# Retention layer and FP4 feed-forward: the steps of the second LayerNorm's chain at three other places, and another order of the last four tiles

**Profiler page.** The page is one execution under the profiler, slowest core; times in us unless marked ns, Lnnn a source line. Parts: engine busy times, 40 slices in busy tenths (PEclk is TensorE's granted clock), DMA queues, the critical chain, the costliest instruction groups (busy, mean ns, idle before and its releaser), DMA issues.

```text
span 630.0 us, 13834 instructions
## 1 busy us (share of the span) xinstructions
PE 585.7 (93%) x4304; PEld 499.9 (79%) x4304; DVE 538.0 (85%) x1309; ACT 336.6 (53%) x836; POOL 228.6 (36%) x260
## 2 busy tenths in 40 slices
PE   6999999999999999999998696979999999999944
PEld 3788888787878788888887575868999999888844
DVE  6577788889888988988898757878999999999986
ACT  3346666676767576766666553424453544445332
POOL 2111123343434343343433205445455445444430
PEclk9999999999999999999999989789999999999997
DMA  7510111011001101110110000000010100000011
GB/s 202 195 51 10 51 52 34 20 50 50 24 26 50 43 11 46 50 42 8 50 33 18 9 10 1 0 2 0 1 35 2 34 17 18 18 18 29 6 34 67
DMA packets 24967, 22.30 MB, mean 35 GB/s; under 512 B 2010, under 2 KB 21859, under 8 KB 24931
## 3 DMA queue, kind: packets, MB, share of 16 engines
q1 hardware_dynamic: 24114, 20.27, 10.6%
q10 hardware_dynamic: 816, 1.57, 0.9%
HBM read 17.63 MB, written 4.20 MB: 35 GB/s over the span
## 4 chain that ended last, share of the span: by engine, by line
DVE 36%; issue 22%; PE 20%; ACT 12%; POOL 6%; DMA 2%; DVEq 1%; ACTq 0%; POOLq 0%
PE wide_banks L1241 9%; ACT shared L437 5%; DVE shared L809 4%; DVE shared L1018 4%; DVE shared L804 4%; PE mixed L1304 3%; POOL shared L1209 3%; DVE h_amax L789 3%; POOL shared L1214 2%; ACT shared L452 2%; PE upd_y L1241 2%; PE mixed L1297 2%; ACT squares L429 2%; DVE stats L643 1%; DVE resid L639 1%
## 5 line engine op out<-in xcount | busy, mean ns | idle before, releaser
L1214 POOL TENSOR_TENSOR shared<-shared,h_scale 128x704 f32<-128x704 bf16 x32 | 44.4, 1388 | 91.6 <-DVE shared L809 83.7
L408 ACT ACTIVATE shared<-shared 128x704 bf16<-128x704 f32 x32 | 25.3, 792 | 91.5 <-POOL shared L1209 91.5
L437 ACT ACTIVATE shared<-opened,rstd 128x64 f32<-128x64 f32 x256 | 64.7, 335 | 13.4 <-DVE rstd L722 13.1
L1241 PE MATMUL wide_banks<-wgu_hi,xq_hi 128*128 128x512 f32 (+1 forms) x192 | 62.7, 409 | 8.4 <-DVE xq_lo L1010 8.4
L1241 PE MATMUL wide_banks<-win_hi,x_hi 128*128 128x512 f32 x192 | 68.5, 438 | 2.0 <-DVE win_lo L886 1.6
L1304 PEld LDWEIGHTS mixed<-shared 128*128 128x128 f32 x512 | 62.0, 192 | 2.8
L1209 POOL TENSOR_TENSOR shared<-shared,h_inv 128x704 f32<-128x704 f32 x32 | 44.5, 1391 | 46.3 <-DVE h_inv L800 46.3
L1304 PE MATMUL mixed<-shared 128*128 128x64 f32 x512 | 60.6, 271 | 0.0
L1241 PE MATMUL wide_banks<-win_lo,x_hi 128*128 128x512 f32 x192 | 60.5, 396 | 0.0
L1241 PE MATMUL wide_banks<-win_hi,x_lo 128*128 128x512 f32 x192 | 60.4, 396 | 0.0
L1165 POOL TENSOR_TENSOR x_lo<-xf,x_hi 128x256 fp32r<-128x256 f32 x32 | 23.3, 727 | 100.2 <-ACT x_hi L389 50.2
(11 more groups left out here) (146 smaller groups left out, 1491.0 us busy)
## 6 DMA issues: line engine op xcount, KB each, us to landing
xf<-in_x_feat SPq DMA_DIRECT2D x32, 128.0 KB, 2.2
tab<-in_tables SPq DMA_DIRECT2D x16, 256.0 KB, 2.7
xt<-in_x_tok SPq DMA_DIRECT2D x32, 128.0 KB, 2.1
out<-x SPq DMA_DIRECT2D x32, 128.0 KB, 1.7
x<-in_w_in ACTq DMA_DIRECT2D x3, 512.0 KB, 5.9
w<-in_w_gu SPq DMA_DIRECT2D x1, 1408.0 KB, 7.9
w<-in_w_down SPq DMA_DIRECT2D x1, 704.0 KB, 9.1
wgu_lo<-pow_dram SPq DMA_DIRECT2D x1, 576.0 KB, 4.5
```

Of the source, the lines that this page charges most:

```text
L408: act.activation(h_size[:, b], h_unit[:, b], ACT.Abs, scale=SIZE_BY).then_inc(h_fp4["rounder_ready"], 1)
L437: last = act.activation(gated[:, b, cols], opened[:, b, cols], ACT.Copy, scale=rstd[:, b, 1 + k:2 + k])
L1214: pool.tensor_tensor(over_blocks(hq[:, b]), over_blocks(h_steps[:, b]), spread(h_fp4["scale"][:, b]), ALU.mult).then_inc(h_fp4["ready"], 1)
L1241: last = pe.matmul(dst, lhs, rhs, start=k == 0, stop=k == len(parts) - 1)
```

**Starting point.**

- median of 3 runs: 630.76 us (629.58 to 631.18)
- the profiled execution's own time: 631.85 us
- its span: 630.0 us
- granted TensorE clock, mean: 0.973
- busy: TensorE, VectorE, ScalarE, GpSimd: 93%, 85%, 53%, 36%
- 480 to 600 us: TensorE, VectorE busy: 119.86, 115.81 of 120 us
- 600 to 630 us: TensorE, VectorE busy: 12.92, 21.72 of 30 us
- VectorE's add of tile 27 starts: 603.89 us
- TensorE idle before turning h of tile 31: 5.45 us, until 615.50 us
- VectorE's `split_h` of tile 31 starts: 617.90 us
- last step of VectorE's last chain: 626.92 us, for 0.16 us
- ScalarE's last `norm_out`: 627.11 us, for 0.60 us

**Reference program.**

```python
def fp4_quant_dequant(x):            # blocks of 16 along the last dim
    scale = max(max|xb| / 6, 1e-12)
    q = GRID[searchsorted(MID, |xb / scale|)] * sign(xb) * scale
def _L0_ffn_ref(x, w_gate, w_up, w_down):
    gate = fp4_linear(x, w_gate); y = fp4_linear(x, w_up)
    h = silu(gate) * y
    return fp4_linear(h, w_down)
x = _layernorm(x + _L0_attn_ref(x, ...))
x = _layernorm(x + _L0_ffn_ref(x, ...))
```

**Change tried.** The ten steps of the chain are placed otherwise in the bodies: one before `h_inverse`, one behind `gate_up`, one between `h_shift` and `h_round`. In the tail, `split_h` of tiles 30 and 31 comes ahead of the chains; the chain of tiles 24 to 27 is spread over bodies 32 to 34; the last four tiles have one chain instead of three; `h_to_unit` and `rescale_h` of tile 31 are VectorE's; and the last two tiles are normalised by VectorE.

```diff
@@ sync
-            with sp.Fori(0, CHUNKS) as c:
+            with sp.Fori(0, CHUNKS - 1) as c:
                 for b in range(2):
                     store(c, b)
+            for b in range(2):
+                sp.wait_ge(last_ready, b + 1)
+                sp.dma_start(out_dram[CHUNKS - 1, b], x1[:, TILES - 2 + b]).then_inc(stored[b], 16)
@@ scalar, ffn_body
-                if k == 0 and valid(n - 12) and valid(n - 1):
+                if k == 0 and valid(n - 12) and valid(n):
                     for slot in (2, 3):
                         norm_out(n - 12 + slot, slot, n - 8)
-                if isinstance(n, int) and n == TILES + 1:
+                if n == TILES + 1:
+                    for slot in (2, 3):
+                        norm_out(TILES - 3 * QUAD + slot, slot, TILES - 2 * QUAD)
+                elif n == TILES + 2:
                     for slot in range(QUAD):
                         norm_out(TILES - 2 * QUAD + slot, slot, TILES - QUAD)
-                elif isinstance(n, int) and n == TILES + 2:
+                elif n == TILES + QUAD:
                     for slot in (0, 1):
-                        norm_out(TILES - QUAD + slot, slot, TILES - 2)
-                elif isinstance(n, int) and n >= TILES + 3:
-                    norm_out(n - 5, (n - 5) % QUAD, n - 4)
+                        norm_out(TILES - QUAD + slot, slot, TILES)
@@ vector, ffn_body (the old places of the steps are in the listing above)
+                chain = valid(first) and n < TILES
+                if n > TILES:
+                    return last_bodies(n, b, slots)
...
                 if quant:
                     h_scale(n - 1, 1 - b)
+                if chain:
+                    if k == 0:
+                        quad_moments(n - 5, slots)
+                    elif k == 1:
+                        quad_square(done, slots)
                     elif k == 2:
                         quad_fine_square(done, slots)
                     elif k == 3:
+                        quad_root(done, slots, first)
+                if quant:
+                    h_inverse(n - 1, 1 - b)
+                if n == TILES:
+                    h_to_unit(n - 1, 1 - b)
+                if valid(n + 1):
+                    split_xq(n + 1, 1 - b)
                 if valid(n - 3):
                     split_h(n - 3, 1 - b)
+                if valid(n):
+                    gate_up(n)
+                if chain:
+                    if k == 0:
+                        quad_var(done, slots)
+                    elif k == 1:
+                        quad_product(done, slots)
                     elif k == 2:
                         quad_fine_product(done, slots)
+                    elif k == 3:
+                        quad_shift(done, slots)
+                if n == TILES:
+                    quad_moments(n - 5, slots)
+                    quad_var(done, slots)
+                    quad_guess(done, slots)
+                    quad_square(done, slots)
+                if quant:
+                    h_shift(n - 1, 1 - b)
+                if chain:
+                    if k == 0:
+                        quad_guess(done, slots)
+                    elif k == 1:
+                        quad_fine(done, slots)
                     elif k == 2:
                         quad_poly(done, slots)
                 if quant:
                     h_round(n - 1, 1 - b)
+                if n == TILES:
+                    rescale_h(n - 1, 1 - b)
+
+            def last_bodies(n, b, slots):
+                done = QUAD_STEPS * (TILES // QUAD - 2)
+                if n == TILES + 1:
+                    split_h(TILES - 2, 0)
+                    add_out(TILES - 4, 0)
+                    out_stats(TILES - 4, 0)
+                    quad_product(done, slots)
+                    quad_fine(done, slots)
+                    quad_fine_square(done, slots)
+                    quad_fine_product(done, slots)
+                elif n == TILES + 2:
+                    add_out(TILES - 3, 1)
+                    split_h(TILES - 1, 1)
+                    out_stats(TILES - 3, 1)
+                    quad_poly(done, slots)
+                    quad_root(done, slots, TILES - 2 * QUAD)
+                    quad_shift(done, slots)
+                else:
+                    add_out(n - 5, 1 - b)
+                    out_stats(n - 5, (n - 5) % QUAD)
+                if n == TILES + QUAD:
+                    whole_chain(TILES - 1, done + QUAD_STEPS, slots, TILES - QUAD)
+                    for t in (TILES - 2, TILES - 1):
+                        norm_last(t, t % QUAD)
+
+            def norm_last(n, slot):
+                dve.wait_ge(quad_ready, TILES)
+                dve.tensor_scalar(x1[:, n], x1[:, n], quad["rstd"][:, slot:slot + 1], quad["shift"][:, slot:slot + 1],
+                                  ALU.mult, ALU.add).then_inc(last_ready, 1)
+
+            def h_to_unit(n, b):
+                dve.wait_ge(h_fp4["step"], H_STEPS * n + 3)
+                dve.wait_ge(h_fp4["rounded"], n - 1)
+                dve.tensor_tensor(over_blocks(h_unit[:, b]), over_blocks(h), spread(h_fp4["inv"][:]), ALU.mult).then_inc(h_fp4["step"], 1)
+
+            def rescale_h(n, b):
+                dve.wait_ge(hT_done, n)
+                dve.wait_ge(h_fp4["rounded"], n + 1)
+                dve.tensor_tensor(over_blocks(hq[:, b]), over_blocks(h_steps[:, b]), spread(h_fp4["scale"][:, b]), ALU.mult).then_inc(h_fp4["ready"], 1)
@@ gpsimd, ffn_body
-                if valid(n - 1):
+                if valid(n - 1) and n < TILES:
                     h_to_unit(n - 1, 1 - b)
...
-                if valid(n - 1):
+                if valid(n - 1) and n < TILES:
                     rescale_h(n - 1, 1 - b)
```

More of the change, by code:

```diff
@@ L225, in retention_ffn @@
         resid2_done, stats2_done, quad_step = sem("resid2_done"), sem("stats2_done"), sem("quad_step")
+        last_ready = sem("last_ready")
         quad_ready, out_ready, xq_ready = sem("quad_ready"), sem("out_ready"), sem("xq_ready")
@@ L1028, in ffn_body @@
                 out, quant = valid(n - 5), valid(n - 1)
-                first = n - QUAD - (QUAD + k)
-                spread_chain = (not isinstance(n, int) or n < TILES) and valid(first)
+                first = n - 2 * QUAD - k
+                chain = valid(first) and n < TILES
                 done = QUAD_STEPS // QUAD * first
+                if n > TILES:
+                    return last_bodies(n, b, slots)
                 if out:
@@ L1037, in ffn_body @@
                 if out:
-                    out_stats(n - 5, (k - 5) % QUAD)
+                    out_stats(n - 5, (n - 5) % QUAD)
                 if quant:
                     h_scale(n - 1, 1 - b)
[L1041 to L1056, removed]
+                if chain:
[3 more added lines that the diff above has]
+                        quad_square(done, slots)
                     elif k == 2:
@@ L1059, in ffn_body @@
                     elif k == 3:
-                        quad_shift(done, slots)
+                        quad_root(done, slots, first)
[5 more added lines that the diff above has]
+                    split_xq(n + 1, 1 - b)
                 if valid(n - 3):
                     split_h(n - 3, 1 - b)
-                if spread_chain:
-                    if k == 1:
-                        quad_square(done, slots)
+                if valid(n):
[5 more added lines that the diff above has]
+                        quad_product(done, slots)
                     elif k == 2:
                         quad_fine_product(done, slots)
[L1068 to L1072, removed]
+                    elif k == 3:
[12 more added lines that the diff above has]
+                        quad_fine(done, slots)
                     elif k == 2:
@@ L1075, in ffn_body @@
                 if quant:
-                    h_shift(n - 1, 1 - b)
                     h_round(n - 1, 1 - b)
[L1078 to L1083, removed]
+                if n == TILES:
+                    rescale_h(n - 1, 1 - b)
```

**Estimate beforehand.** VectorE, at about 7.05 us per tile, was taken to pace the second half, with TensorE's 6.86 us the limit afterwards. Sum: 630.8 - 4 (steady part) - 5 (tail) = 621.8 us, range 618.8 to 625.8 us.

**After the run.** New time over old: 0.9843, so faster.

| | before | after |
|---|---|---|
| median | 630.24 us (4 runs, 629.58 to 631.18) | 620.38 us (4 runs, 620.32 to 620.80) |
| the profiled execution's own time | 631.85 us | 620.80 us |
| its span | 630.0 us | 619.0 us |
| first down-projection of tile 4, before any changed step | 438.25 us | 436.46 us |
| from there to VectorE's add of tile 27 | 165.64 us | 160.60 us |

The ratio is 0.9843, with a 95% interval of 0.9827 to 0.9858: 9.9 us less. The two traces differ by 11.0 us. Of these 1.8 us lie ahead of the first step that the change moves (from 8 to 16 us the granted clock was 0.95 in the one and 1.00 in the other), and aren't the change's. The rest splits into 5.0 us up to the add of tile 27 and 4.2 us in the tail.

The account below looks back on a forecast made before the run.

Parts of the forecast that it names:

- The main cause of the steady 5.0 us: Second stage: the chain's guess on 4 elements per partition, SBUF-only on VectorE, can't run beside GpSimd's multiply; 1.24 us.
- The rival of a second wait, beside GpSimd's rescaling: Steps' new places fall beside GpSimd's rescaling: a second 1.2 us wait per tile, about 640 us; chance of slower 0.02.
- TensorE is the next limit: Second stage: with VectorE at 6.6 to 6.8 us per tile, TensorE's 6.86 us becomes the limit.
- The steady term: From tile 4's start to the add of tile 27: that add at 599.8 instead of 603.89 us, 4 us gained.
- the old distance of 1.6 us: VectorE's add of tile 27 was still to lag 1.6 us, after 23 periods of 6.86 us and 2.15 us of matmuls.
- The tail's mechanisms: Tail: the split of tile 30 goes ahead of the chain, and one chain of 2.4 us replaces three serial ones.
- The last turn starts about 3 us earlier: Tail, TensorE: idled 5.45 us before; with the split of tile 30 first, its last turn starts about 3 us earlier.
- The tail term: Tail: the last normalised tile at about 622.5 instead of 627.7 us, counted as 5 us gained.
- 9 us for the three serial chains: Tail, after the split of tile 31: three serial chains filled 9 us until 627.1; one of 2.4 us replaces them.
- VectorE in GpSimd's place: Tail: saves 0.5 us but delays the split of tile 29; nothing counted for it.
- The slow clock that the range allowed for: Tail: TensorE may run at the low clock after a new idle stretch; reason given for the range 618.8 to 625.8 us.

**Why the prediction was right, and where its terms were off.**

The kernel went from 630.24 to 620.38 us; 621.8 us was forecast, as 4 us in the steady part and 5 us in the tail. The traces show 5.0 and 4.2 us. Somewhat over half of the gain comes from tiny VectorE steps that no longer wait for GpSimd, the rest from the order of the work on the last tiles.

**The main cause of the steady 5.0 us was foreseen.** The forecast said that a VectorE step of 4 columns, set right behind the split of x, waits for GpSimd's multiply of h, 1.24 us instead of about 0.15. That is shown: a free-standing 4-column operation put back at that place took 1.30 us with its input in SBUF, and ended within 0.02 us of GpSimd's multiply, but 0.16 us with its input in PSUM. With only the steps' places changed and the old tail kept, the kernel took 625.77 us. The Trainium skill, "SBUF — State Buffer", section "Who interferes with whom", calls the port pair of the two engines an exclusive lock and names `tensor_scalar` among the operations that can take it, when it runs in a two-port mode. By that rule the operation with its input in SBUF waits, and the trace agrees with 1.30 us. The forecast spoke of any SBUF-only VectorE operation, and that is too wide: a statistics operation of 256 columns, input and output in SBUF, set behind the split of h, took 0.405 to 0.418 us all 24 times, and the kernel's own one at 516.09 us took 0.42 us in the midst of GpSimd's rescaling (515.19 to 516.58).

**The rival of a second wait, beside GpSimd's rescaling, didn't come.** It would have given about 640 us. At the new places none of the chain's tiny operations lasted over 0.19 us. The margin was small: the step ahead of the reciprocal starts at 523.49 us, and the rescaling ended at 523.43. Before the change, a step that did fall beside the rescaling lasted 1.22 us (610.63 to 611.85, the rescaling until 611.83).

**TensorE is the next limit, as forecast.** It starts a down-projection every 6.86 us until the tail. VectorE, which before waited for it nowhere between 430 and 590 us, now waits 18.8 us there. Some 8 us of extra VectorE work, spread over 24 bodies, left the stretch from tile 4's down-projection to the add of tile 27 at 160.60 us.

**The steady term was too small by 1 us, and the step that failed is VectorE's distance behind TensorE.** The forecast took 6.6 to 6.8 us for VectorE's tile, less than TensorE's 6.86, and still kept the old distance of 1.6 us. An engine that needs less than its period catches up. With only the steps' places changed, the first adds behind tile 4's came 6.49 and 6.60 us apart, and the distance from the end of the products to the add, counted with 2.15 us of matmuls, fell from 1.52 to 0.89 us in these two bodies and stayed there; with the whole change the add of tile 27 starts 0.9 us behind its products (596.17 to 597.06). That is 0.7 us of the missing 1. The remaining 0.2 us is the last period of TensorE, 6.64 us. The forecast's 6.55 us for VectorE's lightest tile was no pure work either: 0.47 us of it is a wait for GpSimd. Most of the gain is this distance, not TensorE's rate: from tile 4's to tile 27's down-projection TensorE itself gained 1.8 us (159.40 to 157.56), and the lag of tile 27's add behind the start of its products fell by 3.2 us (6.24 to 3.04).

**The tail's mechanisms were right.** "The last turn starts about 3 us earlier": from the add of tile 27 it is 8.70 us instead of 11.61. With the splits of h put back behind the chain the kernel took 625.16 us; with three chains again for the last four tiles, 623.61 us. By their traces these are worth 3.6 and 2.1 us; together more than the 4.2 us of the whole tail, so they aren't additive. Of the 3.6 us, 2.1 are the later turn, and 1.5 are matmuls at a granted clock of 0.50.

**The tail term was too large by about 1 us, and the step that failed is its last one.** The last tile was to be normalised 5 us earlier, and the end with it. It was, by 5.4 us: 18.4 us behind the add of tile 27 instead of 23.8. But the end gained only 4.2 us. One chain makes four tiles ready at once, and their four stores stand in a row: from the last normalised tile to the end it is 3.6 us (615.44 to 619.0) instead of 2.3 (627.71 to 630.0). With three chains again it is 2.2 us (617.66 to 619.9). The forecast had no term for it. Its 9 us for the three serial chains were also read a little long: they filled 8.3 us (618.77 to 627.08).

**VectorE in GpSimd's place, for the two multiplies of tile 31's h, was counted as nothing**, and with both back on GpSimd the kernel took 620.88 us, which the intervals don't tell from 620.38.

**The slow clock that the range allowed for came, and cost next to nothing.** In the profiled execution after the change the granted clock was 0.54 from 602.2 to 605.7 us. The down-projection of tile 29 took 3.95 us for it (601.81 to 605.76) instead of 2.4 us (at full clock, in the kernel with three chains). But the turn behind it had to wait for the split of tile 30, which ended at 605.62 us. A kernel with the same tail and two VectorE probes far ahead of it had no slow stretch there, and its tail took 21.88 us against 21.94.

The low clock was no new danger either: the kernel before had it on its last turn, behind the 5.45 us of idle time. From that turn's start to the start of the last product it took 4.62 us at a clock of 0.50 until 619.40 us, and 2.84 us after the change at 1.00. Before the change, TensorE's last turn and the start of its last product:

```profile
615.50 1.51 PE L1414 MATMUL wide_banks<-ident,shared 128*128 128x128 f32 x6 [5.45 <-DVE win_lo L921]
...
620.12 0.88 PE L1241 MATMUL upd_y<-win_hi 128*128 128x256 f32 x6
```

The two errors nearly cancel (1 us too little, 1 us too much), and that the sum came this close is luck to that extent. The medians show 9.9 us and the two parts sum to 9.2; the remaining 0.7 us isn't explained. It is within the 3 us by which the start of tile 4's down-projection differs between the profiled executions (435.25 to 438.25 us), ahead of all that was changed.

**What to carry to other kernels.**

Look for tiny VectorE operations that last over a microsecond and see whether their end falls on the end of a GpSimd instruction: such a step is cheap behind or ahead of GpSimd's work, or when it reads PSUM. Before pricing the fix, find the engine that will be next (here 6.86 us per tile against VectorE's 7.02 before the change), and ask whether the freed engine also catches up with it, since its old lag is part of the gain. When serial chains at the end are merged into one, count what then leaves all at once.

**What the runs showed of the hardware.**

- Not every VectorE operation waits for GpSimd. With GpSimd's multiply running, the splits, which read PSUM, took their usual 0.94 us, and the statistics and the block maximum beside GpSimd's other multiply took 0.42 and 0.88 us, before and after the change. The chain's 4-column operations in SBUF lasted up to 1.35 us at their old places (the one at 599.16 us, with the multiply from 599.11 to 600.50).
- The same idle time of TensorE ended differently. After 2.09 us of it the clock fell, about 1 us into the new work, in the profiled execution after the change, and didn't in the kernel with three chains for the last four tiles. With the splits of h put back, again after 2.09 us, it was 0.50 from the first matmul on (601.58 to 604.60 us). The windows of the first two, first after the change (stretch, length, busy us of TensorE, its weight loads, VectorE, ScalarE, GpSimd, then the granted clock):

```profile
599.15:601.20 2.05, 0.00 (x0) 0.02 (x1) 2.02 (x6) 0.79 (x1) 0.00 (x0) 1.00 0.00 0
601.20:602.20 1.00, 0.99 (x9) 1.00 (x10) 0.90 (x7) 0.10 (x1) 0.00 (x0) 0.92 0.00 0
602.20:605.70 3.50, 3.50 (x17) 3.30 (x16) 3.29 (x5) 1.68 (x3) 0.00 (x0) 0.54 0.22 75
605.70:611.00 5.30, 5.16 (x43) 4.99 (x42) 4.04 (x15) 2.47 (x5) 0.00 (x0) 1.00 0.00 1
```

and with three chains:

```profile
597.96:600.00 2.04, 0.00 (x0) 0.03 (x1) 2.01 (x7) 0.79 (x1) 0.00 (x0) 1.00 0.00 0
600.00:602.00 2.00, 1.99 (x17) 2.00 (x18) 1.79 (x8) 1.11 (x2) 0.00 (x0) 1.00 0.00 0
```

The matmuls of the slow stretch run at the lower of the clock's two levels, 1.2 instead of 2.4 GHz: six of them took 1.48 us instead of 0.88.
